# Cross-attention and mixture-of-experts kernel: in four of fifteen groups the second maximum job moves behind the second pair of scores

## The chip, the cores and the metric

The kernel runs on one core of a Trainium2 chip. The metric is the device time of one execution in microseconds (us). TensorE is called PE, VectorE DVE, ScalarE ACT, GpSimd POOL and SyncE SP, as in the profile.

## The reference

A layer normalisation of 1600 queries (16 x 100, width 256) is followed by cross-attention with 16 heads of width 16 over 23,104 keys, then by a feed-forward part with eight low-rank experts. What matters here is the attention:

```python
q, k = _fq_sym(q, axis=-1), _fq_sym(k, axis=-1)     # rounded to 127 steps
v = _fq_sym(v, axis=2)
attn = softmax(einsum('bhqd,bhkd->bhqk', q, k))
attn = _fq_unsigned(attn, axis=-1)                  # rounded to steps of row maximum / 255
out = einsum('bhqk,bhkd->bhqd', attn, v)
```

The rounding of `attn` needs the largest score of each query before the exponentials are used. So the kernel computes the scores twice: a first pass for the maxima only, and a second for exponentials, sums and values.

## The kernel before

**Two passes, one head apart.** While the second pass works on head h, the first pass works on head h + 1. The first pass of head 0 stands ahead of all (312 jobs with nothing beside them), and the last head has no first pass beside it. Fifteen heads therefore have both.

**Bodies and groups.** The second pass takes a head in four blocks of 400 queries, and a block in three bodies (c = 0, 1, 2). A body has 15 groups, and a group has four tiles of 128 keys. That makes 15 x 4 x 3 = 180 bodies with jobs. The code calls a body `later` when c is 1 or 2. The body with c = 0 has extra work: one more tile (`yx`, line 1389), the copy of the accumulator of the block before by ACT (`acc_s`, line 1058), and its way out (`turn_out`, in group 6).

**One group s on PE, in order:** scores of tiles 0 and 1 (`score_tile`, line 1377), the group's jobs (`job`, line 1302), scores of tiles 2 and 3, the sums of the group before (`sum_group`, line 1346, eight matmuls in four column tiles), and the values of the group two before (`value_group`, line 1356, four matmuls). With c = 0 group 1 has no sums, and group 2 has those of two groups and the extra tile's.

**A job** is one tile of 128 queries against 978 keys of the next head: two matmuls side by side on different rows of the array, with 48 rows each. DVE reduces the result to one maximum per query (`mpart`, line 1165). There are 26 jobs in a body: one in groups 2, 6, 10 and 14 (`SINGLE`), two in the eleven others. Job results lie in two buffers, `s1_buf(n)` with n mod 2. So job n waits in `pe.wait_ge(s1_free, at + n + 1)` until job n - 2 has been reduced.

**Scores** lie in a ring of three banks (`S2_RING`). Score t waits until ACT has made the exponential of tile t - 3 (line 1064). So the score of tile 3 of a group needs the exponential of tile 0 of the same group. Before ACT makes the exponentials of group 2 with c = 0 it copies the accumulator (line 1058), and that copy waits for the value matmuls of group 1:

```python
if not later and s == LAG_PV:
    act.wait_ge(summed, YR + groups_before(h, b, 0))
    act.wait_ge(pv_done, YR + groups_before(h, b, 0))
    act.wait_ge(rsum_done, block_of(h, b))
    act.activation(acc_s[:], ACC, ACT.Copy).then_inc(evicted, 1)
```

**Other queues.** POOL rounds a group's exponentials to `xh` (line 984). SP loads keys for the jobs (`K1`, line 768) and values (`vwin`, line 837); it waits for counts of jobs and of value groups, so it follows their order and not their place in the group.

Of the kernel before, what the change touches and what calls it, by code (L numbers as in the profile page):

```python
# [74 lines left out]

SINGLE = (2, 6, 10, 14)
JOBS_AT = [1 if s in SINGLE else 2 for s in range(GROUPS)]
REGION = BTILES * P
REGIONS = [(0, REGION), (REGION, REGION), (2 * REGION, NK - 2 * REGION)]
KROWS = ((0, 0), (16, 0), (32, 0), (48, 1), (64, 1), (80, 2))  # L80
# [9 lines left out]
SLOTS_HEAD = BLOCKS * SLOTS_BLOCK + 2  # L90
assert sum(JOBS_AT) == JOBS and CSIZE % 2 == 0 and DUP == 64
assert Q_STEPS + 1 + RING * LOOP_N <= STEPS - 2
# [43 lines left out]
def build(nc, x, ctx, Wq, bq, Wkv, bkv, Wp, bp, Wr, br, W1, b1, W2, b2, A1, B1, A2, B2, out):  # L136
    stack = ExitStack()
    with stack:
# [188 lines left out]
        def s2_bank(j):  # L327
            return psum[:, 4 + j % S2_RING, 0:QB]
# [4 lines left out]
        def block_of(h, b):  # L333
            return BLOCKS * h + b
# [4 lines left out]
        def tiles_before(h, b, c):  # L339

            return TILES * block_of(h, b) + 1 + BTILES * c

        def body_of(h, b, c):
            return BODIES * h + BODY_C * b + c
# [3 lines left out]
        def s1_at(h, b, c, pass1):  # L348

            if pass1:  # L350
                return PRO_SLOTS + SLOTS_HEAD * h + SLOTS_BLOCK * b + JOBS * c
            return PRO_SLOTS + SLOTS_HEAD * (H - 1) + 2 * b
# [720 lines left out]
        def _(dve):  # L1073
# [88 lines left out]
            def job(cp, t, j, at, n):  # L1162

                dve.wait_ge(s1_ready, at + n + 1)
                dve.tensor_reduce(mpart[:, t, ds(2 * cp + j, 1)], s1_buf(n)[:, :, 0:CHALF], AX.XY, ALU.max)\  # L1165
                    .then_inc(s1_free, 1)
# [45 lines left out]
            def body(h, b, c, pass1, later=False):  # L1212
# [7 lines left out]
                for s in range(GROUPS):  # L1220
                    if pass1:
                        for _ in range(JOBS_AT[s]):
                            job(BODY_C * b + c, done % QT_TILES, done // QT_TILES, at, n)
# [12 lines left out]
        def _(pe):  # L1236
# [55 lines left out]
            def job(head, cp, t, j, at, n, first=False):  # L1292

                if t == 0:
                    pe.wait_ge(k1_in[j], 32 * (BODIES * head + cp + 1))
                for piece in range(2):
                    if first and j == 0 and t == QS_PARTS[piece][0]:
                        pe.wait_ge(qs_in[piece], 96 * (head + 1))
                pe.wait_ge(s1_free, at + n + 1)
                for k in range(2):  # L1300
                    top, end = HALVES[k]
                    last = pe.matmul(s1_buf(n)[:, k, 0:CHALF], QS[top:end, t * P:(t + 1) * P], K1[top:end, j, 0:CHALF],  # L1302
                                     start=True, stop=True)
                last.then_inc(s1_ready, 1)

            def maxima(head, at):

                pe.wait_ge(m3_ready, head + 1)
                pe.wait_ge(s1_free, at + 2)
                pe.transpose(psum[0:3 * QT_TILES, 0, :].bitcast(BF16)[:, 0:P], m3[:].rearrange("p a t -> p (a t)"),  # L1310
                             identb[:]).then_inc(s1_ready, 2)
# [19 lines left out]
            def turn_out(B, at, n):  # L1331

                pe.wait_ge(evicted, B + 1)
                pe.wait_ge(s1_free, at + n + 1)
                for s in range(BLOCKS):
                    last = pe.matmul(s1_buf(n)[0:SEQ, 0, 32 * s:32 * s + HD + 1], acc_s[:, s * SEQ:(s + 1) * SEQ], sel[:],  # L1336
                                     start=True, stop=True, skip_group_check=True)
                last.then_inc(s1_ready, 2)

            def sum_group(T, g, start):  # L1340


                if g >= 0:
                    pe.wait_ge(exp_done, S2_RING + T + GT * (g + 1))
                for j in range(GT):
                    last = pe.matmul(ACC[32 * j:32 * j + HD + 1, :], ones[:], y[:, g % YR, j, :],  # L1346
                                     start=(start and j > 0), stop=True, skip_group_check=True)
                last.then_inc(summed, 1)

            def value_group(before, g):  # L1350

                if g >= 0 and g % 5 == 0:
                    pe.wait_ge(v_in[g // 5], 16 * (before + 1))
                pe.wait_ge(rounded_y, YR + g + 1 + GROUPS * before)
                for j in range(GT):
                    last = pe.matmul(ACC[32 * j:32 * j + HD, :], vwin[:, g % GROUPS // 5, GT * (g % 5) + j, :],  # L1356
                                     xh[:, g % YR, j, :],
                                     start=False, stop=True, skip_group_check=True)
                last.then_inc(pv_done, 1)

            def body(h, b, c, pass1, later=False):
                if b is None:
                    maxima(h + 1, s1_at(h, BLOCKS, 0, True))
                    return
                at = s1_at(h, b, c, pass1)
                if later:
                    at = at + 2
                T = tiles_before(h, b, c)
                queries = QT[0:MROW, h % 3, ds(b * QB, QB)]
                done = extra = 0  # L1370

                def score_tile(s, j):

                    if s < GROUPS:
                        t = GT * s + j
                        pe.wait_ge(exp_done, T + t + 1)
                        pe.matmul(s2_bank(t), K3[0:MROW, h % 2, ds(c * REGION + t * P, P)], queries,  # L1377
                                  start=True, stop=True).then_inc(s2_ready, 1)

                def next_jobs(count):  # L1380
                    nonlocal done
                    for _ in range(count if pass1 else 0):
                        job(h + 1, BODY_C * b + c, done % QT_TILES, done // QT_TILES, at, done + extra, not later)
                        done += 1

                for s in range(GROUPS):
                    if s == 0 and not later:
                        pe.wait_ge(exp_done, T + S2_RING - 1)
                        pe.matmul(s2_bank(S2_RING - 1), K3[0:MROW, h % 2, LASTK:NK], queries, start=True, stop=True)\
                            .then_inc(s2_ready, 1)  # L1390

                    score_tile(s, 0)
                    score_tile(s, 1)
                    next_jobs(JOBS_AT[s])
                    score_tile(s, 2)
                    score_tile(s, 3)

                    g = s - LAG_SUM
                    if not later and g == 1:
                        pe.wait_ge(evicted, block_of(h, b) + 1)  # L1400
                        pe.wait_ge(exp_done, S2_RING + T)
                        pe.matmul(ACC[0:HD + 1, :], ones_x[:], yx[:], start=True, stop=True, skip_group_check=True)\  # L1402
                            .then_inc(summed_x, 1)
                        sum_group(T, 0, True)
                    if later or g != 0:
                        sum_group(T, g, False)
                    g = s - LAG_PV
                    if not later and g == 1:
                        pe.wait_ge(vxw_in, 16 * (block_of(h, b) + 1))
                        pe.wait_ge(rounded_yx, block_of(h, b) + 1)  # L1410
                        pe.matmul(ACC[0:HD, :], vxw[:], xhx[:], start=False, stop=True,
                                  skip_group_check=True).then_inc(pv_done_x, 1)
                        value_group(body_of(h, b, c), 0)
                    if later or g != 0:
                        value_group(body_of(h, b, c), g)
                    if not later and s == EPI_SLOT:
                        turn_out(block_of(h, b), at, done)
                        extra = 2

            def head_start(h, pass1):  # L1420
# [5 lines left out]
                pe.sem_inc(pe_passed, 1)  # L1426

            bodies(pe, body, head_start)

            pe.wait_ge(exp_done, S2_RING + tiles_before(H, 0, 0) - 1)  # L1430
# [34 lines left out]
```

## Time and profile before

| | us |
|---|---|
| median of 3 runs | 8896.69 |
| lowest and highest | 8896.11, 8897.56 |
| the profiled execution, its own time | 8894.89 |
| its span in the trace | 8893.1 |

| engine | busy us | share of the span |
|---|---|---|
| PE | 8160.2 | 92% |
| DVE | 6557.8 | 74% |
| ACT | 5482.6 | 62% |
| POOL | 5204.3 | 59% |

The mean granted clock of PE is 0.952 of full speed over the span. The span starts with the projections and the maxima of head 0. The bodies with jobs follow and fill most of it, then come the last head and the feed-forward part. In the rows below a time is that of the start of an instruction, or of a run of the same instructions, from the span's start; "x4" is the number of instructions in the run, and the duration is from the start of the first to the end of the last. A matmul's duration holds its way through the array, so the next one starts before it ends.

### The profile page before, as it was taken

What the parts mean: (1) busy time and instruction counts of PE and PEld (TensorE: products, weight loads), DVE (VectorE), ACT (ScalarE), POOL (GpSimd) and SP (SyncE); (2) the same over time, 40 slices, a digit from 0 to 9 for tenths busy, and PEclk for the clock granted to TensorE, in tenths of its full rate; (3) what the DMA queues carried; (4) which work ended last, traced back from release to release, by engine and by line L of the source; (5) the groups of instructions that cost most, each with busy time, mean ns of one, the idle gap of its engine ahead of it and who ended that gap; (6) DMA issues with size and microseconds to landing.
All of it is one profiled execution on the core that took longest, in us unless ns stands there. A gap on an engine that the chain in (4) does not pass through costs nothing.

```text
span 8893.1 us, 223893 instructions
## 1 busy us (share of the span) xinstructions
PE 8160.2 (92%) x60312; PEld 2568.3 (29%) x60312; DVE 6557.8 (74%) x6161; ACT 5482.6 (62%) x12138; POOL 5204.3 (59%) x3573
## 2 busy tenths in 40 slices
PE   8934899999999999999999999999999999988588
PEld 4510222222222222222222222222222222222343
DVE  8969877777777777777777777777777777710466
ACT  2300576767676767676767676767767676777233
POOL 5724465656565656565656565656656565666356
PEclk9955899999999999999999999999999999999789
DMA  5663001020202020202020202010111111010100
GB/s 162 209 137 112 14 14 32 12 34 12 35 12 34 11 34 12 34 11 34 12 34 12 34 11 34 12 27 19 26 20 25 21 21 25 18 23 7 26 4 4
DMA packets 305414, 303.94 MB, mean 34 GB/s; under 512 B 50718, under 2 KB 297802, under 8 KB 300458
## 3 DMA queue, kind: packets, MB, share of 16 engines
q1 hardware_dynamic: 304682, 303.13, 15.5%
q8 instruction: 20, 0.33, 0.0%
q14 instruction: 40, 0.33, 0.0%
q10 hardware_dynamic: 672, 0.16, 0.0%
HBM read 226.31 MB, written 76.71 MB: 34 GB/s over the span
## 4 chain that ended last, share of the span: by engine, by line
PE 66%; DVE 15%; issue 13%; ACT 2%; POOL 2%; DVEq 1%; DMA 1%; SPq 0%; ACTq 0%; POOLq 0%
PE psum L1377 22%; PE psum L1346 19%; PE psum L1302 13%; DVE mpart L1165 12%; PE psum L1356 4%; PE psum L1267 3%; ACT y L1064 1%; POOL mix L410 1%; PE psum L670 1%; DVEq L1165 1%; PE psum L1336 1%; DVE act_c L550 1%; PE psum L1402 1%; PE psum L643 0%; PE psum L1279 0%
## 5 line engine op out<-in xcount | busy, mean ns | idle before, releaser
L1165 DVE TENSOR_REDUCE mpart<-psum 128x978 f32 x4992 | 5655.7, 1172 | 1440.1 <-PE psum L1302 1302.5
L1064 ACT ACTIVATE y<-psum 128x400 f32<-128x400 f32 x11520 | 5083.7, 504 | 2020.7 <-PE psum L1377 1942.2
L984 POOL TENSOR_SCALAR xh<-y 128x1600 f16<-128x1600 f32 x2880 | 4397.9, 1527 | 2774.3 <-PE psum L1356 2064.4
L1377 PE MATMUL psum<-QT,K 99*128 x11520 | 3100.9, 340 | 75.7 <-ACT y L1064 70.0
L1346 PE MATMUL psum<-y,ones 128*17 128x400 f32 x23048 | 2538.3, 507 | 0.0
L1302 PE MATMUL psum<-K,QS 48*128 48x489 bf16 x9984 | 1752.1, 390 | 354.3 <-DVE mpart L1165 194.3
L1377 PEld LDWEIGHTS psum<-QT,K 99*128 x11520 | 877.8, 97 | 2557.0 <-issue 2380.0
L1356 PE MATMUL psum<-xh,vwin 128*16 128x400 f16 x11528 | 1019.5, 335 | 0.7 <-POOL xh L984 0.7
L1302 PEld LDWEIGHTS psum<-K,QS 48*128 48x128 bf16 x9984 | 431.8, 93 | 1642.2 <-issue 945.4
L1346 PEld LDWEIGHTS psum<-y,ones 128*17 128x17 f32 x23048 | 401.9, 95 | 644.6 <-ACT y L1064 386.6
L1356 PEld LDWEIGHTS psum<-xh,vwin 128*16 128x16 f16 x11528 | 322.0, 90 | 630.0 <-POOL xh L984 364.9
L1207 DVE RECIPROCAL rsum<-psum 100x4 f32<-100x4 f32 x65 | 11.9, 183 | 488.3 <-PE psum L1336 488.3
L550 DVE TENSOR_TENSOR act_c<-act_a,combB 128x400 f32<-128x400 f32 x256 | 314.4, 1300 | 55.4 <-ACT act_a L444 55.4
L1267 PE MATMUL psum<-wkv,srcT 128*128 128x512 f32 x736 | 324.8, 594 | 0.0
L1027 ACT ACTIVATE mT<-psum 39x128 bf16<-39x128 bf16 x16 | 4.3, 271 | 501.2 <-PE psum L1310 501.2
L410 POOL TENSOR_TENSOR mix<-mix,act_c 128x400 f32<-128x400 f32 x224 | 294.9, 1352 | 2.3 <-DVE act_c L550 2.3
L444 ACT ACTIVATE act_a<-psum,b1c 128x400 f32<-128x400 f32 x256 | 152.2, 594 | 166.1 <-PE psum L659 101.9
L953 POOL TENSOR_TENSOR vin<-vin,vinv 128x5120 f32<-128x5120 f32 x9 | 98.7, 10966 | 244.5 <-DMA vin<-v_float 244.5
L659 PE MATMUL psum<-t1d,b1T 128*128 128x400 f32 x512 | 216.3, 531 | 18.8 <-ACT act_a L444 16.9
L406 POOL TENSOR_SCALAR mix<-act_c 128x400 f32<-128x400 f32 x32 | 24.1, 764 | 274.7 <-DVE act_c L550 274.7
L1267 PEld LDWEIGHTS psum<-wkv,srcT 128*128 128x128 f32 x736 | 136.8, 191 | 154.9 <-issue 154.9
L923 POOL TENSOR_TENSOR kq<-kv,kinv 128x256 f32<-128x256 f32 x200 | 118.0, 622 | 90.5 <-DVE kinv L1120 90.5
(180 smaller groups left out, 2159.5 us busy)
## 6 DMA issues: line engine op xcount, KB each, us to landing
K<-kT_parts SPq DMA_DIRECT2D x204, 240.0 KB, 8.2
vwin<-v_int SPq DMA_DIRECT2D x579, 80.0 KB, 1.9
K<-kT_parts SPq DMA_DIRECT2D x772, 45.8 KB
kT_parts<-part SPq DMA_DIRECT2D x135, 256.0 KB, 3.3
K<-kT_parts SPq DMA_DIRECT2D x102, 242.0 KB, 8.4
src<-in_ctx_dram SPq DMA_DIRECT2D x46, 512.0 KB, 4.6
v_float<-kv SPq DMA_DIRECT2D x45, 512.0 KB, 5.2
vin<-v_float SPq DMA_DIRECT2D x9, 2560.0 KB, 12.7
```

Of the source, the lines that this page charges most:

```text
L410: pool.tensor_tensor(mix[:, f, :], mix[:, f, :], act_c[:, i % CR, :], ALU.add).then_inc(mixed, 1)
L444: act.activation(act_a[:, i % AR, :], psum[:, bank, 0:QB], ACT.Gelu_apprx_tanh, bias=b1c[:, f:f + 1])\
L550: dve.tensor_tensor(act_c[:, i % CR, :], act_a[:, i % AR, :], combB[:, e, :], ALU.mult)\
L659: pe.matmul(psum[:, bank, 0:QB], b1T[:, f * P:(f + 1) * P], t1d[:, e, :], start=False, stop=True, skip_group_check=True).then_inc(p_ready, 1)
L984: pool.tensor_scalar(xh[:, g % YR, :, :], y[:, g % YR, :, :], INT_STEP, 0.0, ALU.mult, ALU.add)\
L1064: act.activation(y[:, s % YR, j, :], s2_bank(GT * s + j), ACT.Exp).then_inc(exp_done, 1)
L1165: dve.tensor_reduce(mpart[:, t, ds(2 * cp + j, 1)], s1_buf(n)[:, :, 0:CHALF], AX.XY, ALU.max)\
L1267: last = pe.matmul(kv_psum(t)[:, 0:width], srcT[:, k.r, c, t * P:(t + 1) * P], w, start=(c == 0), stop=(c == DC - 1))
L1302: last = pe.matmul(s1_buf(n)[:, k, 0:CHALF], QS[top:end, t * P:(t + 1) * P], K1[top:end, j, 0:CHALF], start=True, stop=True)
L1346: last = pe.matmul(ACC[32 * j:32 * j + HD + 1, :], ones[:], y[:, g % YR, j, :], start=(start and j > 0), stop=True, skip_group_check=True)
L1356: last = pe.matmul(ACC[32 * j:32 * j + HD, :], vwin[:, g % GROUPS // 5, GT * (g % 5) + j, :], xh[:, g % YR, j, :], start=False, stop=True, ...
L1377: pe.matmul(s2_bank(t), K3[0:MROW, h % 2, ds(c * REGION + t * P, P)], queries, start=True, stop=True).then_inc(s2_ready, 1)
```

## The change

In groups 1, 4, 8 and 12 of each body, the second of the two jobs is issued behind the scores of tiles 2 and 3 and not behind the first job. The order of the jobs among themselves stays. All four groups have two jobs before and after, so DVE's code isn't touched.

```diff
 SINGLE = (2, 6, 10, 14)
 JOBS_AT = [1 if s in SINGLE else 2 for s in range(GROUPS)]
+SPLIT = (1, 4, 8, 12)
...
                     score_tile(s, 0)
                     score_tile(s, 1)
-                    next_jobs(JOBS_AT[s])
+                    next_jobs(1 if s in SPLIT else JOBS_AT[s])
                     score_tile(s, 2)
                     score_tile(s, 3)
+                    if s in SPLIT:
+                        next_jobs(1)
```

## Rows read from the trace of the kernel before

**Rows 1.** The page, part 1: busy us, share of the span, instructions.

```profile
PE 8160.2 (92%) x60312; PEld 2568.3 (29%) x60312; DVE 6557.8 (74%) x6161; ACT 5482.6 (62%) x12138; POOL 5204.3 (59%) x3573
```

**Rows 2.** Windows: length, busy PE, PEld, DVE, ACT, POOL, clock, DMA share, GB/s.

```profile
1059.90:7711.40 6651.50, 6452.69 (x51518) 1880.85 (x51519) 5197.15 (x4738) 4662.66 (x10570) 4014.64 (x2669) 0.99 0.12 22
```

**Rows 3.** Waits, 3000 to 3500 us: us in total, times, longest.

```profile
PEld psum L1302 <- DVE mpart L1165: 19.8, 53, 0.4
```

**Rows 4.** Timeline of PE, body with c = 1, groups 7 to 10.

```profile
3064.19 0.51 PE L1377 MATMUL psum<-QT,K 99*128 x2
...
3066.57 0.51 PE L1377 MATMUL psum<-QT,K 99*128 x2
3067.01 0.85 PE L1302 MATMUL psum<-K,QS 48*128 48x489 bf16 x4
3067.80 0.55 PE L1377 MATMUL psum<-QT,K 99*128 x2
...
3069.24 0.51 PE L1377 MATMUL psum<-QT,K 99*128 x2
3069.69 0.59 PE L1302 MATMUL psum<-K,QS 48*128 48x489 bf16 x4
3070.21 0.54 PE L1377 MATMUL psum<-QT,K 99*128 x2
...
3071.65 0.51 PE L1377 MATMUL psum<-QT,K 99*128 x2
3072.09 0.38 PE L1302 MATMUL psum<-K,QS 48*128 48x489 bf16 x2
3072.41 0.66 PE L1377 MATMUL psum<-QT,K 99*128 x2
3073.00 0.87 PE L1346 MATMUL psum<-y,ones 128*17 128x400 f32 x8
...
3073.97 0.51 PE L1377 MATMUL psum<-QT,K 99*128 x2
```

**Rows 5.** Timeline of DVE in the same body: two job B reductions.

```profile
3066.26 1.17 DVE L1165 TENSOR_REDUCE mpart<-psum 128x978 f32 x1
...
3068.64 1.17 DVE L1165 TENSOR_REDUCE mpart<-psum 128x978 f32 x1
```

**Rows 6.** Timeline of all engines in the same body: job B's weight load.

```profile
3067.48 0.10 PEld L1302 LDWEIGHTS psum<-K,QS 48*128 48x128 bf16 x2 [0.38 <-DVE mpart L1165]
```

**Rows 7.** Timeline of PE in the same body: groups 1 and 2 begin.

```profile
3049.39 0.51 PE L1377 MATMUL psum<-QT,K 99*128 x2
...
3052.12 0.51 PE L1377 MATMUL psum<-QT,K 99*128 x2
```

**Rows 8.** Timeline of all engines, body with c = 0, groups 8 and 9.

```profile
3030.98 0.10 PEld L1302 LDWEIGHTS psum<-K,QS 48*128 48x128 bf16 x2 [0.37 <-DVE mpart L1165]
...
3032.71 0.51 PE L1377 MATMUL psum<-QT,K 99*128 x2
```

**Rows 9.** Timeline of PE, body with c = 0, groups 1 and 2.

```profile
3010.80 0.51 PE L1377 MATMUL psum<-QT,K 99*128 x2
...
3012.05 0.51 PE L1377 MATMUL psum<-QT,K 99*128 x2
3012.49 0.35 PE L1356 MATMUL psum<-xh,vwin 128*16 128x400 f16 x4
...
3014.26 0.34 PE L1377 MATMUL psum<-QT,K 99*128 x1 [0.26 <-ACT y L1064]
```

**Rows 10.** Timeline of ACT, body with c = 0, groups 1 and 2.

```profile
3011.18 0.90 ACT L1064 ACTIVATE y<-psum 128x400 f32<-128x400 f32 x2 [0.51 <-PE psum L1377]
3012.43 0.90 ACT L1064 ACTIVATE y<-psum 128x400 f32<-128x400 f32 x2 [0.34 <-PE psum L1377]
3013.21 0.51 ACT L1058 ACTIVATE acc_s<-psum 128x400 f32<-128x400 f32 x1
3013.59 1.71 ACT L1064 ACTIVATE y<-psum 128x400 f32<-128x400 f32 x4
```

## The prediction

> **What bounds the kernel now.** I read the page first. TensorE (PE) is busy for 92% of the span, VectorE (DVE) for 74%, ScalarE (ACT) for 62% and GpSimd for 59% [rows 1], so a gain must shorten PE's own sequence. The windows view gives the part that the change touches: the fifteen heads with jobs are 15 x 4 x 3 = 180 bodies (60 with c = 0, 120 with c = 1 or 2), and in a stretch of 6651.5 us that holds nearly all of them PE is busy for 6452.7, at a granted clock of 0.99 [rows 2]. That is the upper (2.4 GHz) of TensorE's two levels, and it leaves nothing to win.
>
> The waits, over 500 us (13 bodies), show one wait inside the groups that DVE causes: a job's weight load waits for a reduction of `mpart`, 53 times in 13 bodies, so four times a body, about 0.37 us each counted from the load before [rows 3]. The PE timeline of one body with c = 1 shows where. Groups 7, 8 and 9 have two jobs each, group 10 has one. Group 7 lasts 66.57 - 64.19 = 2.38 us, group 8 69.24 - 66.57 = 2.67, group 9 71.65 - 69.24 = 2.41, group 10 73.97 - 71.65 = 2.32 [rows 4]. In group 8 the jobs keep PE from 67.01 to the next score at 67.80, 0.79 us; in group 9 the same two jobs take 70.21 - 69.69 = 0.52 [rows 4]. The 0.27 between is the stall. Its cause is in the DVE timeline: with two buffers, job B of group 8 (a group's jobs are A and B) needs job B of group 7 reduced. That reduction runs from 3066.26 for 1.17, to 3067.43, and B's load starts at 3067.48 [rows 5, 6]. The other stalled groups of such a body are 1 (52.12 - 49.39 = 2.73) [rows 7], 4 and 12 (2.67 each by the same view). These are the four groups that the change names. With c = 0 they are 1, 5, 8 and 12.
>
> **The change, part by part.** No instruction is added or removed. In four groups of every body job B (two matmuls with their loads) moves behind scores 2 and 3. DVE's order of reductions, SP's order of loads (it waits for job counts) and GpSimd's work stay as they are; no DMA moves past another. The last head and the first 312 jobs have no such place.
>
> *Removed:* the stall. B was released 67.48 - 66.57 = 0.91 after its group began.
>
> *Added:* one more change of matmul shape, and B's time after score 3. The one-job group gives this without a model: score 0 at 71.65, job at 72.09, score 2 at 72.41, the sums at 73.00, the next group at 73.97 [rows 4]. In a split group B stands where the sums stood, at 1.35: a job follows score 1 by 0.27 (score 1 starts 0.51 - 0.34 = 0.17 after score 0, the job 0.44), and the sums follow score 3 by 0.27 too (score 3 at 72.41 + 0.66 - 0.34 = 72.73) [rows 4, 9]. B is ready to go there, since its buffer has been free since 0.91. After B the sums begin 0.32 later, if they follow a job as score 2 follows the single job (72.09 to 72.41); this hand-over from a job to the sums is not in the trace. Then 0.97 to the next group. A split group takes 1.35 + 0.32 + 0.97 = 2.64, or 2.63 with the rounding of the rows; I take 2.63.
>
> *Group 1, c = 1 or 2.* Behind it stands a one-job group, whose job needs only a reduction long done. So 2.73 - 2.63 = 0.10 is kept. The range is 0.08 to 0.10.
>
> *Groups 4, 8, 12, c = 1 or 2.* 2.67 - 2.63 = 0.04 to 0.05 is saved in the group itself, but a two-job group follows, and DVE is late next. Its B needs group 8's B reduced: that reduction starts at 3068.64 and lasts 1.17 [rows 5], so B is free at 69.81 + 0.05 = 69.86. It now wants to go at 69.69 + 0.22 = 69.91 (0.22 is what a second job adds, 0.59 less 0.38). The slack is 0.05, and the split uses all of it. Already group 9 in this row is 2.41 and not 2.38, which I read as PE's sequencer held up to the release and then too late with the next score. So the pair may win 0.05, or lose the 0.03 to 0.06 of that hold-up again. Bounds: -0.01 and +0.05; I take 0.02 for each of three, 0.06 a body.
>
> Together 0.16 x 120 = 19 us (bounds 0.07 x 120 = 8 and 0.25 x 120 = 30).
>
> *Groups 4, 8, 12, c = 0.* Group 8's B is released at 3030.98, group 9's B could be free 2.38 later (69.86 - 67.48), at 33.36, and wants to go at 3032.71 + 0.45 + 0.22 = 33.38 [rows 6, 8]. There is no slack: what the split saves DVE takes back. Group 4, not stalled now, becomes at most 2.63 - 2.38 = 0.25 longer, but group 5's B waits for DVE, by 0.27 as above, and swallows that. Sum 0.
>
> *Group 1, c = 0.* It has no sums, and the value matmuls behind it free the copy of the accumulator, for which ACT's exponentials of group 2 wait. Now: group at 3010.80, two stalled jobs to 12.05, value at 12.49, last two exponentials from 12.43, copy at 13.21, next exponential at 13.59, score 3 of group 2 at 14.26 [rows 9, 10]. Split: score 3 waits for the first exponential, which starts at 11.18. In group 2 it comes 14.26 - 13.59 = 0.67 after its exponential, so here at 11.85; B follows 0.27 later at 12.12, value 0.32 later at 12.44, ending 12.79 (0.35 long). The exponentials, 0.40 apart, go at 11.98 and 12.38 and hold the copy to 12.76 only. It can start near 12.81 in place of 13.21, and all behind it, score 3 of group 2 too, is 0.40 earlier; nothing after it waits for DVE, which has idle time there. In some of the fifteen blocks at a head's start group 1 has no stall; I count 0.40 for 53 of 60: 21 us (bounds 0.25 x 53 = 13, if ACT's turns hide a part, and 0.40 x 60 = 24).
>
> The sum is 19 + 21 = 40 us. The rows are those of the profiled execution, whose own time is 8894.9 around a span of 8893.1, 1.8 below the median of 8896.7, so the saving is taken from the median: 8857. The bounds of the terms give 8 + 13 = 21 to 30 + 24 = 54, so 8843 to 8876.
>
> **A rule that speaks against it.** After a single job, whose matmul lasts 0.38, the score of another shape starts 0.32 after the job's start, so before the job has ended [rows 4]; the split adds one such change in each of 720 groups. The Trainium skill ("TensorEngine Tiling (Array Packing)", Key Properties) says that going from one tiling mode to another drains TensorE. Read as a full drain, the rows speak against it, and by 0.32 the sum stays at 8857; the sums, in four column tiles, are yet another shape, so for them the trace doesn't decide. A sum that waits for all of the job's 0.38 is the second rival.
>
> **Rivals.**
> 1. *DVE takes back all of the pairs, and the copy doesn't move.* For it: the slack of 0.05 above. Against it: in c = 0 the copy follows ACT's exponential, and they move. Only group 1 with c > 0 is left: 0.10 x 120 = 12, so 8885. Chance 0.07.
> 2. *The hand-over from a job to the sums waits for the job's end:* 0.38 in place of 0.32. It costs 0.06 x (480 + 60) = 32 (the other 180, c = 0, have the 0.07 that DVE held), leaving 8 us of gain: 8889. That is what the rule of the Trainium skill would make of it. Chance 0.06.
> 3. *Slower: the sums' weight load is exposed too.* 0.38 + 0.10 for a load (a load row lasts 0.10 [rows 6]) is 0.48, 0.16 over my 0.32: 0.16 x 540 + 0.09 x 180 = 103 of cost against 40, so +63: 8960. It decides from about 0.10 a split, (40 + 18 + 13) / 720. Against it: both changes of shape in the body have their load hidden: the score comes 0.32 after a job that adds 0.22 when another follows it, the job 0.27 after a score that takes 0.17 [rows 4], so 0.10 over either. Chance 0.06.
> 4. *Nothing to measure,* because all gains are given back where a head ends. Those waits are chains of fixed length after the last reduction, which also comes earlier. Chance 0.02.
>
> **The numbers.** The forecast, 8838 to 8879, has 0.79. Above it lie rivals 1, 2 and 4 (0.15) and 3 (0.06). Bounds for 8 in 10: 8840 to 8884, which takes in nearly rival 1. A measurement of this kernel can tell 0.2%, 18 us: faster (under 8879) 0.79, same 0.15, slower 0.06.
>
> **What would show it.** Right: with c = 1, groups 1, 4, 8 and 12 at 2.63, each with a job alone, scores, a job alone, and the sums 0.31 to 0.32 after it; no DVE wait on those B jobs, but one near zero on the B of groups 5, 9 and 13, whose lengths rise to 2.39 to 2.44; with c = 0 the copy some 2.0 us after group 1 begins (2.41 now), and pairs 4+5, 8+9, 12+13 unchanged. Wrong: sums 0.38 or more behind the job, a stalled group 9 of 2.5 or more, or a copy that stays.

## The result

The changed kernel takes 8866.8 us (median of 7 runs, 8865.4 to 8870.3) against 8896.5 for the kernel before (7 runs). The ratio is 0.9969, with a 95% interval of 0.9959 to 0.9978: 29.7 us faster, outside the 0.2% that I gave as no change. I had said 8857 with 8840 to 8884. The two profiled executions differ by 26.6 us (8894.89 and 8868.33). Of all executions, one of an experiment's kernel (groups 4, 8 and 12 split) took 10,220.8 us at a mean granted clock of 0.705, and its ratio leaves it out.

Part 1 of the page, of the kernel after:

```profile
PE 8204.1 (93%) x60312; PEld 2566.4 (29%) x60312; DVE 6557.1 (74%) x6161; ACT 5411.8 (61%) x12138; POOL 5204.3 (59%) x3573
```

The instruction counts are those of before [rows 1], and DVE's busy time too. PE's busy time has risen by 44 us although the span is shorter, because this figure hides short waits. A score's record lasts 0.34 us and the next score can start 0.17 after it, so a wait between two scores counts as busy up to that length: the two scores behind a single job show 0.66 where an undisturbed pair shows 0.51. The stall between two jobs did leave a visible gap of 0.09 before, and that gap is gone. Waits are better read in the view made for them. The same 500 us as in [rows 3], after:

```profile
PEld psum L1303 <- DVE mpart L1166: 4.3, 20, 0.3
```

53 waits, 19.8 us in all, have become 20 with 4.3 us. All 20 lie in bodies with c = 0, in their groups 2, 5, 9 and 13. The change did what it says. The timeline of PE for a body with c = 1, groups 7 to 10 (the same four as in [rows 4]), shows what it cost:

```profile
3046.41 0.51 PE L1378 MATMUL psum<-QT,K 99*128 x2
...
3048.78 0.51 PE L1378 MATMUL psum<-QT,K 99*128 x2
3049.23 0.38 PE L1303 MATMUL psum<-K,QS 48*128 48x489 bf16 x2
3049.54 0.66 PE L1378 MATMUL psum<-QT,K 99*128 x2
3050.14 0.38 PE L1303 MATMUL psum<-K,QS 48*128 48x489 bf16 x2
3050.45 0.87 PE L1347 MATMUL psum<-y,ones 128*17 128x400 f32 x8
...
3051.41 0.51 PE L1378 MATMUL psum<-QT,K 99*128 x2
3051.86 0.60 PE L1303 MATMUL psum<-K,QS 48*128 48x489 bf16 x4
3052.39 0.55 PE L1378 MATMUL psum<-QT,K 99*128 x2
...
3053.84 0.51 PE L1378 MATMUL psum<-QT,K 99*128 x2
```

Group 8 is now 51.41 - 48.78 = 2.63 us (2.67 before), group 9 is 53.84 - 51.41 = 2.43 (2.41 before). The pair is 5.06 against 5.08. The body of [rows 4] is not quite typical: before, group 9 was 2.41 in a quarter of the 120 such bodies and 2.38 in the others. The medians of the 120 are 2.68 and 2.38 before, 2.63 and 2.42 after, so the pair is the same to 0.01. Job B stands 1.36 into its group, and the sums follow it after 0.31. In group 9 the next score follows job A by 0.53, against 0.52 in the unstalled group 7, and the pair of scores behind it shows 0.55 against 0.51: B is held up by next to nothing, and score 3 is late all the same.

The timeline of PE for groups 1 and 2 of a body with c = 0 (compare [rows 9]):

```profile
3003.23 0.51 PE L1378 MATMUL psum<-QT,K 99*128 x2
...
3004.52 0.38 PE L1303 MATMUL psum<-K,QS 48*128 48x489 bf16 x2
3004.83 0.35 PE L1357 MATMUL psum<-xh,vwin 128*16 128x400 f16 x4
3005.11 0.51 PE L1378 MATMUL psum<-QT,K 99*128 x2
...
3005.87 0.79 PE L1378 MATMUL psum<-QT,K 99*128 x2
```

and of ACT (compare [rows 10]):

```profile
3003.61 1.69 ACT L1065 ACTIVATE y<-psum 128x400 f32<-128x400 f32 x4 [0.51 <-PE psum L1378]
3005.28 0.50 ACT L1059 ACTIVATE acc_s<-psum 128x400 f32<-128x400 f32 x1
3005.68 1.69 ACT L1065 ACTIVATE y<-psum 128x400 f32<-128x400 f32 x4
```

The value matmuls end at 3005.18, and the copy of the accumulator starts 0.10 later, 2.05 us into group 1. Before it was 2.41 (13.21 - 10.80). The last score of group 2 starts at 05.87 + 0.79 - 0.34 = 3006.32, 3.09 into group 1; before it was 3.46 (14.26 - 10.80). So 0.37 of the 0.40 forecast is there. In the median of the 45 bodies that don't begin a head, group 1 is 0.08 shorter and group 2, which waits behind the copy, 0.28.

I added up the lengths of all 180 bodies by the timeline. They are 25.4 us shorter in all:

| bodies | count | each, us | all, us |
|---|---|---|---|
| c = 0, not first of a head | 45 | -0.36 | -16.2 |
| c = 0, first of a head | 15 | +0.16 | +2.4 |
| c = 1 or 2 | 120 | -0.10 | -11.6 |

The other 1.2 us of the profiled 26.6 lie outside these bodies, and I have no cause for them. The second line was not in the forecast.

### The profile page after: what moved, and what is told of

Read it like the earlier page. It is cut to its first block, busy times and chain, and to the rows that moved or that the text cites. A ratio compares the mean times of both kernels' runs of the same rounds, so it can differ in the third digit from the quotient of the medians.

```text
span 8866.5 us, 223893 instructions
## 1 busy us (share of the span) xinstructions
PE 8204.1 (93%) x60312; PEld 2566.4 (29%) x60312; DVE 6557.1 (74%) x6161; ACT 5411.8 (61%) x12138; POOL 5204.3 (59%) x3573
## 4 chain that ended last, share of the span: by engine, by line
PE 84%; DVE 6%; issue 5%; POOL 2%; ACT 1%; DMA 1%; SPq 0%; DVEq 0%; ACTq 0%; POOLq 0%
PE psum L1378 30%; PE psum L1347 26%; PE psum L1303 15%; PE psum L1357 6%; DVE mpart L1166 3%; PE psum L1268 2%; ACT y L1065 1%; POOL mix L411 1%; PE psum L671 1%; PE psum L1337 1%; DVE act_c L551 1%; PE psum L1405 1%; POOL kq L924 1%; POOL kq L931 1%; PE psum L644 0%
## 5 line engine op out<-in xcount | busy, mean ns | idle before, releaser
L1065 ACT ACTIVATE y<-psum 128x400 f32<-128x400 f32 x11520 | 5007.0, 506 | 2063.2 <-PE psum L1378 1971.0
L1378 PE MATMUL psum<-QT,K 99*128 x11520 | 3180.6, 341 | 68.3 <-ACT y L1065 55.7
```

Of the source, the lines that this page charges most:

```text
L1065: act.activation(y[:, s % YR, j, :], s2_bank(GT * s + j), ACT.Exp).then_inc(exp_done, 1)
```

## The experiments

Ratios are to the kernel before, run beside each on the same chip (8895.6 us for e1, e2, e4 and e5, 8893.2 for e3, e7 and e8). Each edit is shown against the changed kernel where nothing else is said.

**One group alone, and the other three.** Two kernels:

```diff
-SPLIT = (1, 4, 8, 12)
+SPLIT = (1,)            # e1_group1
+SPLIT = (4, 8, 12)      # e2_groups_4_8_12
```

> Only group 1 split, groups 4, 8 and 12 as before. Theory 1 (in a run of three two-job groups DVE takes back in the next group what the split saved; group 1 is followed by a one-job group and keeps it): all of the gain is here. Group 1 keeps 0.08 x 120 = 10 us with c = 1 or 2, and 0.36 x 45 plus 0.25 x 8 = 18 us with c = 0, less up to 4 us at the head starts: 24 to 28 us faster, as the whole change or 1 us off it. Theory 2 (each of the four groups is worth the same): 30 / 4 = 7 to 8 us faster.

> Groups 4, 8 and 12 split, group 1 as before. Theory 1: groups 4, 8 and 12 end 0.04 to 0.06 earlier with c = 1 or 2 and the group behind each is 0.04 longer, 0.01 x 3 x 120 = 0 to 4 us faster in all, so within 0.1% of before. Theory 2: three quarters of 30, 22 us faster.

Group 1 alone: 8869.2 us, 0.9968 (0.9956 to 0.9980), 26.4 us faster. The other three: 8892.2 us, 0.9995 (0.9986 to 1.0005), which is no difference. The waits in 3000 to 3500 us, of the first and then the second:

```profile
PEld psum L1303 <- DVE mpart L1166: 16.3, 44, 0.4
```

```profile
PEld psum L1303 <- DVE mpart L1166: 7.5, 28, 0.4
```

The kernel that removes most of the waits (19.8 to 7.5 us) gains nothing that can be told from zero (3.5 us); the one that removes few of them has nearly all of the gain. That is theory 1, and theory 2 falls.

**Only the bodies with c = 0.**

```diff
-next_jobs(1 if s in SPLIT else JOBS_AT[s])
+next_jobs(1 if s == 1 and not later else JOBS_AT[s])
...
-if s in SPLIT:
+if s == 1 and not later:
     next_jobs(1)
```

> Group 1 split only in the bodies with c = 0. Theory 1 (the copy of the accumulator and not the stall is most of it there): c = 0 bodies 0.36 shorter, the others as before, 0.36 x 45 + 0.25 x 8 = 18 us faster, less up to 4 us at the head starts. Rival (the copy is no part of it, only the stall of 0.25 less 0.15 for the split): 0.10 x 60 = 6 us faster.

8871.3 us, 0.9973 (0.9961 to 0.9984), 24.4 us faster with 60 moved jobs of the 720. The c = 0 bodies' group 1 is most of the gain; the rival's 6 us falls. It is also more than my 18, and only 2.1 us short of the kernel that adds the 120 bodies with c = 1 or 2, each of which does save 0.08 in group 1 by the timeline. The extra is at the head starts: their c = 0 bodies are 0.54 us shorter, 15 x 0.54 = 8 us. The windows view shows 7.27 us from the start of the same two heads in three kernels. The columns are busy time of each engine, granted clock, DMA share and GB/s. Before:

```profile
2780.43:2787.70 7.27, 7.27 (x33) 1.38 (x33) 3.39 (x4) 3.47 (x8) 2.05 (x2) 0.53 0.00 0
3239.95:3247.22 7.27, 7.27 (x38) 1.72 (x38) 3.91 (x4) 4.37 (x11) 2.17 (x3) 0.68 0.00 0
```

After:

```profile
2773.93:2781.20 7.27, 7.27 (x34) 1.52 (x35) 3.39 (x4) 3.88 (x9) 2.06 (x2) 0.56 0.00 0
3231.26:3238.53 7.27, 7.27 (x34) 1.49 (x35) 3.39 (x4) 3.89 (x9) 2.05 (x2) 0.55 0.00 0
```

Split only with c = 0:

```profile
2778.86:2786.13 7.27, 7.27 (x38) 1.70 (x38) 3.93 (x4) 4.46 (x11) 2.36 (x3) 0.68 0.00 0
3236.26:3243.53 7.27, 7.26 (x37) 1.70 (x38) 3.93 (x4) 4.46 (x11) 2.35 (x3) 0.68 0.00 0
```

At a head's end PE waits for the maxima, and the head's first group runs at the lower clock (1.2 GHz): it takes 4.32 us in place of 2.55 in most heads of all three kernels. How soon the upper level (2.4 GHz) comes back differs. Before, seven of fifteen heads had it for group 1, which then took 1.7 to 1.8 us and not 2.2 to 2.8; after the change none has (2.3 to 2.7), and with c = 0 alone split all have (1.9 to 2.0, as long as a split group 1 takes in the middle of a head). Against before, the change's first bodies of a head are 0.25 us shorter in the eight heads without that early clock and 0.6 longer in the seven that lost it. That explains the second line of the table. If all fifteen had gained the 0.36 of the others, it would be 0.52 x 15 = 8 us more; this is an estimate.

Which instruction pattern brings the clock back earlier was not tested. The kernel with group 1 split in all bodies has the same order of work in its c = 0 bodies as this one, yet its group 1 takes 2.1 to 2.5 us at the head starts. So what differs lies ahead of the wait, in the bodies with c = 1 or 2. That is read from one profiled execution of each, and it can vary between executions too: six of this kernel took 8869.0 to 8872.5 us, with mean clocks of 0.954 and 0.955, and the seventh 8879.9 with 0.953.

**The price of the split with its cover gone.** Two kernels, the one before and the changed one, with this edit in both. The reductions see only half of the keys of each range and last 0.66 us in place of 1.17. Every maximum is lowered by 40, so that no exponential overflows. Both kernels leave out half of the keys in their maxima, so their output is not the reference's; only their times are used (two executions each).

```diff
-dve.tensor_reduce(..., s1_buf(n)[:, :, 0:CHALF], AX.XY, ALU.max)
+dve.tensor_reduce(..., s1_buf(n)[:, :, 0:CHALF // 2], AX.XY, ALU.max)
...
-float(np.log(PMAX)), None, ALU.add
+float(np.log(PMAX)) - 40.0, None, ALU.add
```

> The kernel before, but each DVE reduction takes only the first half of each of its two ranges of keys, and 40 is taken off every maximum so that no exponential overflows. DVE is then some 0.5 us faster per job. Theory 1 (DVE's round trip is the only cause of the stalls): no two-job group is stalled, all last 2.38 us; a body with c = 1 or 2 is 0.34 + 3 x 0.30 = 1.25 us shorter, one with c = 0 about 1.0; the bodies together 150 + 60 = 210 us shorter than before. The first 312 jobs, which stand alone behind DVE, also get shorter, by up to 190 us. Rival (half of the stall is PE's own sequencer): groups 1, 4, 8, 12 still 2.5 us or more.

> The changed kernel with the same short reductions: the price of the split with its cover gone. Theory 1: each split group lasts 2.63 us with c = 1 or 2 and 2.57 with c = 0, against 2.38 for the unsplit one with short reductions: 4 x 0.256 x 120 + 3 x 0.20 x 60 = 123 + 36, and some 5 us in group 1 with c = 0: about 165 us slower than the kernel with short reductions and no split. Rival (the split costs only its change of shape, 0.10 each): 72 us slower.

Without the split 8627.1 us (0.9699, 0.9680 to 0.9718), with it 8787.2 (0.9879, 0.9859 to 0.9899): the same change that gained 30 us now costs 160. The bodies are 217 us shorter than before without the split (210 expected), and the first stage 51 us (at most 190 expected). The timeline of PE, starts of groups 8, 9 and 10 in a body with c = 1, without the split:

```profile
2948.03 0.51 PE L1377 MATMUL psum<-QT,K 99*128 x2
...
2950.41 0.51 PE L1377 MATMUL psum<-QT,K 99*128 x2
...
2952.78 0.51 PE L1377 MATMUL psum<-QT,K 99*128 x2
```

and with it:

```profile
2995.74 0.51 PE L1378 MATMUL psum<-QT,K 99*128 x2
...
2998.37 0.51 PE L1378 MATMUL psum<-QT,K 99*128 x2
...
3000.75 0.51 PE L1378 MATMUL psum<-QT,K 99*128 x2
```

Group 8 is 2.38 and 2.63 us, group 9 is 2.38 in both. With short reductions and no split all groups that were stalled last 2.38. So DVE's round trip (job, reduction, buffer free) is the only cause of the stalls. A split costs 0.25 us with c = 1 or 2 and 0.20 with c = 0, where the stall was 0.30 to 0.34 and 0.26.

Group 1 with c = 0 is the exception: it gains even with no stall to remove. There groups 1 and 2 together last 5.57 us without the split and 5.49 with it, and the copy starts 2.13 and 2.05 us into group 1. Scores 2 and 3 come one job earlier, and with them the exponentials that stand before the copy. So of the 0.36 us that the change gains there, 0.28 is the stall (2.41 to 2.13 for the copy) and 0.08 the order.

**Job B between scores 2 and 3.**

```diff
                     score_tile(s, 2)
-                    score_tile(s, 3)
                     if s in SPLIT:
                         next_jobs(1)
+                    score_tile(s, 3)
```

> In groups 1, 4, 8 and 12 job B stands between scores 2 and 3 and not behind score 3. Theory 1 (the split group's 2.63 us with c = 1 or 2 hold 0.14 of waiting for ACT before score 3 and 0.10 for each change of shape): one more change, but the job covers the wait: B at 1.03, score 3 at 1.35, sums at 1.62, group 2.59. Group 1 saves 0.04 x 120 = 5 us on the change; in the pairs DVE takes the 0.04 back; with c = 0 the copy comes some 0.05 later, 3 us. Together 0 to 5 us faster than the change, 8862 to 8867. Rival (each change of shape costs a full drain and load, 0.2 or more, and the wait for ACT does not matter): groups of 2.75 or more, 10 us or more slower than the change.

8865.5 us, 0.9970 (0.9957 to 0.9982): the same as the change. The timeline of PE, groups 8 and 9 with c = 1:

```profile
3056.03 0.51 PE L1378 MATMUL psum<-QT,K 99*128 x2
3056.48 0.38 PE L1303 MATMUL psum<-K,QS 48*128 48x489 bf16 x2
3056.79 0.34 PE L1378 MATMUL psum<-QT,K 99*128 x1
3057.07 0.38 PE L1303 MATMUL psum<-K,QS 48*128 48x489 bf16 x2
3057.38 0.34 PE L1378 MATMUL psum<-QT,K 99*128 x1
3057.65 0.87 PE L1347 MATMUL psum<-y,ones 128*17 128x400 f32 x8
...
3058.62 0.51 PE L1378 MATMUL psum<-QT,K 99*128 x2
...
3061.11 0.51 PE L1378 MATMUL psum<-QT,K 99*128 x2
```

Group 8 is 2.59 with one change of shape more, since the job now fills the wait for ACT before score 3. Group 9 is 2.49. The pair is 5.08, as before and as after the change (5.06): what a group in front of a two-job group saves, the wait for DVE takes.

**No split, but the pairs staggered.** This edit is against the kernel before. If the stall is only that the next pair comes too early for the round trip, it should come later in its group, and nothing need be added:

```diff
+BEHIND = {0: 0, 3: 0, 7: 0, 11: 0, 1: 2, 5: 2, 9: 2, 13: 2}
...
-                    score_tile(s, 0)
-                    score_tile(s, 1)
-                    next_jobs(JOBS_AT[s])
-                    score_tile(s, 2)
-                    score_tile(s, 3)
+                    for j in range(GT):
+                        score_tile(s, j)
+                        if j == BEHIND.get(s, 1):
+                            next_jobs(JOBS_AT[s])
```

> No group split. Both jobs stay together, but in the first two-job group of a run (0, 3, 7, 11) they stand behind score 0, in the last (1, 5, 9, 13) behind score 2, in the others behind score 1 as before. The same number of shape changes as before, so no hand-over is added. Theory 1 (the stall is the round trip of job to reduction to buffer, and it goes if the next pair comes 0.17 or 0.34 later in its group): first group 2.38, second 2.38 plus a stall of 0.07, third 2.38; group 1 2.38 with no stall. With c = 1 or 2 (0.34 + 3 x 0.23) x 120 = 123 us, with c = 0 about (0.44 + 3 x 0.19) x 60 = 60 us: 183 us faster than before, 8713 us, busy DVE unchanged. Rival (DVE's own rate is the limit over a run of three, so moving jobs only moves the stall): no more than the change itself, 30 us faster.

8751.0 us, 0.9835 (0.9820 to 0.9850): 144.7 us faster than before, and some 115 faster than the change. The timeline of PE, groups 7 to 9 with c = 1:

```profile
3022.14 0.34 PE L1378 MATMUL psum<-QT,K 99*128 x1
3022.42 0.59 PE L1303 MATMUL psum<-K,QS 48*128 48x489 bf16 x4
3022.94 0.68 PE L1378 MATMUL psum<-QT,K 99*128 x3
...
3024.52 0.51 PE L1378 MATMUL psum<-QT,K 99*128 x2
3024.96 0.68 PE L1303 MATMUL psum<-K,QS 48*128 48x489 bf16 x4
3025.58 0.58 PE L1378 MATMUL psum<-QT,K 99*128 x2
...
3027.05 0.68 PE L1378 MATMUL psum<-QT,K 99*128 x3
3027.67 0.59 PE L1303 MATMUL psum<-K,QS 48*128 48x489 bf16 x4
...
3029.43 0.51 PE L1378 MATMUL psum<-QT,K 99*128 x2
```

Groups 7 and 9 are 2.38, and group 8 is 2.53 where I had 2.45: its B still waits 0.09 (0.68 less 0.59), and score 3 is late again. That is 0.17 less per body than expected (0.86 of 1.03). With c = 0 it is 0.74 of 1.0: there the jobs of group 7 wait until DVE has read the buffer that `turn_out` filled in group 6 (into the tile `O`, line 1209, in the kernel before), waits of up to 0.7 us. Score 1 stands behind them and is late too, group 7 grows from 2.73 to 2.90, and the run 7 to 9 saves nothing. The rival, that DVE's rate is the limit, falls: DVE is busy for 6527 us against 6558 before, and the stalls are mostly gone.

## Why the prediction was right, and where it was off

- **What the change removes.** Right: the waits of job B in four groups a body.
- **The price of a split group.** Right: 2.63 us forecast and measured. B goes at 1.36 (1.35 forecast), and the hand-over to the sums, which no row of before showed, is 0.31 (0.32 forecast). A job's matmul lasts 0.38, so the sums don't wait for its end. That settles rivals 2 and 3, and with them the reading of the Trainium skill ("TensorEngine Tiling (Array Packing)", Key Properties) as a full drain: the trace doesn't agree with it in that form. With the cover gone the splits cost 160 us in all.
- **Group 1 with c = 1 or 2.** Right: 0.08 of 0.08 to 0.10, 10 us.
- **The pairs.** The place was right (DVE is late next, group 9 at 2.42 of 2.39 to 2.44), the size was off: I took 0.02 a pair, 7 us, and by the timeline it is under 0.01, 2 us. The experiment that splits these alone finds no difference. I had taken the 2.41 of group 9 before as usual, and it was 2.38 in three bodies of four. My lower bound was also added up wrong: 0.08 less three times 0.01 is 0.05 a body, 6 us, and not 0.07 and 8. With c = 0 the pairs gave nothing, as forecast. So the first half of rival 1 came nearly true, and its second half, a copy that doesn't move, did not.
- **Group 1 with c = 0.** The mechanism was right and carries the gain: 0.36 of 0.40. The copy came 0.10 after the value matmuls' end and not 0.02. The sum already held, without saying so, the 0.08 that needs no stall: it let scores 2 and 3 and their exponentials go one job earlier.
- **The head starts.** Here the sum was off. I counted 0.40 for 53 of 60 bodies, so nothing for seven head starts and 0.40 for the other eight. The seven are those whose clock was up in time. The change lost that, and all fifteen together became 2 us longer, so the term is 16 - 2 = 14 us and not 21. I read a clock of 0.99 over the whole stretch as nothing to win; the windows at the heads show 0.53 and 0.68.
- **Rival 4.** Not so: nothing is given back where a head ends. The bodies are 25.4 us shorter and the span 26.6.

Forecast 40 us, profiled 26.6, measured 29.7. The terms by the timeline are 12 of 19 and 14 of 21. The time fell inside the stated range, with both of its terms at about two thirds of their size.

## What to carry to other kernels

Before moving work out of a stall, ask what the same resource does one step later: a stall in front of more of the same work moves, one in front of slack is gone. Compare the added price (here a change of shape and a wait, 0.25 us) with the stall (0.26 to 0.34), and look for an order that adds nothing: shifting the pairs inside their groups was worth five times as much. A small edit can win most where another engine's one-off step (a copy) hangs on its place, so follow each reader of what stands behind the moved work.

## What was not expected of the hardware

- After PE's wait at a head's end the clock is at the lower level at the start of the next head. Whether group 1 still sees it differs from head to head (0.53 and 0.68 as the mean of the first 7.27 us in two heads of the same kernel), and two kernels with the same order of work at the head starts differ in it throughout. By the estimate above it was worth 8 us here, a quarter of the effect.
- Groups 5, 9 and 13 became 0.04 us longer in all 120 bodies with c = 1 or 2, though by the trace B still starts 0.22 behind A, as in an unstalled group: the next score is 0.01 later and score 3 another 0.03. With short reductions they stay at 2.38, so it hangs on DVE's release. The forecast took it for PE's sequencer held up until the release; no run here shows that step.
- Each change of matmul shape cost about 0.10 us over the streaming time, among all three shapes: a job follows a score by 0.27 where a score would follow by 0.17, and scores or sums follow a job by 0.31 where a job would follow by 0.22.
